# A perceiver layer with a routed feed-forward on one core: K's weights in halves ahead of x, POOL's roots ahead of its splits, two experts' rows by one-hot, and the first w2 splits earlier

## The chip, the cores and the metric

The kernel runs on one core of a Trainium2 chip. The core has a matrix engine (TensorE, PE in the profile), VectorE (DVE), ScalarE (ACT), GpSimd (POOL) and SyncE (SP), which issues most DMAs. Sixteen DMA engines move data between DRAM and the on-chip memories, SBUF and PSUM. The metric is device time in microseconds (us) of one execution.

## The reference

Four images n of 128 tokens and 512 channels (x) pass through three steps, each with a residual; each step's input is layer-normalised.

1. Cross attention. Q comes from x, K and V from a context of 2048 rows per image, with 16 heads of 32 channels. The softmax runs over the queries, not over the context rows.
2. Local attention inside groups of 64 tokens, with 16 heads. Its output is written out in head order and read back in token order.
3. A mixture of 8 experts. A router with 8 logits picks one expert per token. The token's result is relu(x W1 + b1) W2 + b2, times the chosen probability.

```python
sm = softmax(einsum('nlhd,nshd->nlhs', q, k) / sqrt(D), axis=1)
x = x + einsum('nlhs,nshd->nlhd', sm, v).reshape(N, L, H * D) @ Wo + bo
...
expert = argmax(softmax(tokens @ Wr + br), axis=-1)
h = relu(einsum('td,edh->teh', tokens, W1) + b1[None])
y = einsum('teh,ehd->ted', h, W2) + b2[None]          # the chosen e is taken, times max_prob
```

All inputs and outputs are float32.

## The kernel before, in words

The program is written engine by engine. Each engine has its own instruction list in a fixed order, and semaphores join them; no scheduler changes the order. An instruction that waits holds back everything behind it on its engine.

Large matrix products run in a fast format (fp32r). Each operand is split into a high part (a copy) and a low part (raw minus high), and three products are added (high by high, high by low, low by high). So every weight and every context block needs two instructions before TensorE can use it: a copy (`wk_hi`, `ctx_hi`, `w2_hi`) and a subtraction (`wk_lo`, `ctx_lo`, `w2_low`). Small products (Q, scores, transposes, the experts' first layer) are plain float32.

**Start.** SP loads x of image 0, then K's weights `wk` whole, then context block 0, then Q's and V's weights and the rest. VectorE normalises x, and POOL computes the inverse root for it (`inverse_root`, L391). VectorE splits `wk` by column halves and `wv` whole (`split_weights`, L667 and L668). ScalarE makes `ctx_hi` (L525), POOL makes `ctx_lo` (`split_low`, L399). TensorE transposes x (L1049), projects K for block 0 (L1081, 48 matmuls of 128x256), makes Q (L1057), projects V (L1119, 24 matmuls of 128x512), and then scores the first tile (L1137).

**Batches.** An image's 2048 context rows are 16 tiles t. In a step TensorE computes the scores of tile t, a piece of the K or V projection of later blocks, and the weighted sum of tile t-1 (L1164). VectorE takes the maxima (L703), ScalarE the exponentials (L515), POOL scales V (`scale_v`, L413), and in every second step it also makes one `ctx_lo`. Into these steps other work is woven at fixed places: in image 0 the norms and Q of images 1 to 3 (`AT_NORM`) and the splits of the output weights (`AT_HIGH` on VectorE, `AT_LOW` on POOL); in images 1 to 3 the local attention of the image before (`local`). POOL's step t meets VectorE's step t+1, since `scale_v` of t waits for sums that VectorE takes one step later.

**Router and last image.** After the last tile nothing is left to overlap with: `local_last` runs the last image's local attention alone, with idle matmuls (on the identity, results unused) in TensorE's gaps. The weights of experts 0, 1 and 2 are loaded meanwhile. The heads go to DRAM and come back (`mixed`). During that pause `route_first` computes the routing of images 0 to 2, and a one-hot matrix `hot` (L884) with which TensorE gathers and transposes expert 0's rows (`gather`, L1336). POOL scatters all token rows into a slot table in DRAM (L467); the rows of the other experts are read back from there (`xs`) and transposed on TensorE (L1375).

**Experts.** For each k TensorE does `up` (L1386, 32 matmuls) and `down` (L1402, 24 matmuls); the order is up(0), down(0), up(1), transposes for 2, down(1), up(2) and so on. `down(0)` carries the transposes of expert 1's rows in its middle. ScalarE makes `w2_hi` of the next expert (`split_w2`, L593) and the high part of the hidden layer (L601); VectorE makes `w2_low` (L994), takes y (L1003, L1004), and makes a plan for over-full experts once (`make_plan`). `w2_hi` has two buffers, placed over `wo_sb` and what follows it. The third buffer of w1 and w2 comes round again: the loads of expert 3 and later wait for hidden and y of three experts before. Expert k's w2 load is issued after y of expert k-3.

## Time and profile before

| | us |
|---|---|
| median of 3 runs | 791.17 (787.79 to 792.24) |
| the profiled execution | 789.49 |
| its span (first to last instruction) | 787.7 |
| TensorE busy | 745.2 (95%) |
| VectorE busy | 451.6 (57%) |
| ScalarE busy | 456.3 (58%) |
| POOL busy | 183.5 (23%) |

Between the span and the execution's time lie 1.8 us. A busy share is an average over stages: TensorE is at 95%, and what is not busy, or runs at the lower of its two clocks, lies in the start (0 to 28.6 us), in one stretch of the first batch, and from 588 us on. In the timeline a row is a run of equal instructions; the bracket at its end says how long the engine stood idle before it and what released it. A float32 matmul shows as two records (x64 for 32 matmuls), and an fp32r matmul as one. A matmul's own duration includes the pipeline's depth, so the pace is read from start to start.

### The profile page before, as it was taken

To read this page: it belongs to the slowest core of one execution; us is meant where nothing else is said; L and a number is where in the kernel's file an instruction comes from. 1 tells how busy PE (TensorE), PEld (TensorE's weight loads), DVE (VectorE), ACT (ScalarE), POOL (GpSimd) and SP (SyncE) were. 2 spreads that over 40 slices of the span, in tenths; PEclk is the share of its full clock that TensorE was granted. 3 is DMA by queue.
4 is the path that set the end of the run, shared out by engine and by line. 5 is a ranking of instruction groups with operands and counts; after the bars stand their busy time and mean duration, and the time that the engine had idled before them with its cause. 6 is when DMAs were issued, how large, how long until landed. Compare 5 with 4: busy or idle time off the path is not lost.

```text
span 787.7 us, 19263 instructions
## 1 busy us (share of the span) xinstructions
PE 745.2 (95%) x7662; PEld 623.7 (79%) x7662; DVE 451.6 (57%) x825; ACT 456.3 (58%) x2155; POOL 183.5 (23%) x145
## 2 busy tenths in 40 slices
PE   4999989999999999999999999999997788999996
PEld 4888877788878877787878778887886677888985
DVE  6456555456466555646655455666543346858784
ACT  1468647776477778646777875577766122332420
POOL 4124226522122323202332222222211020010000
PEclk9999999999999999999999999999999988999999
DMA  9520002423032413111431511040002987799930
GB/s 331 201 99 29 28 27 61 115 70 108 1 89 75 135 37 100 55 55 53 110 91 46 135 55 55 2 120 17 1 2 77 385 288 153 278 376 393 397 117 13
DMA packets 42156, 94.17 MB, mean 120 GB/s; under 512 B 13007, under 2 KB 13007, under 8 KB 42065
## 3 DMA queue, kind: packets, MB, share of 16 engines
q1 hardware_dynamic: 40768, 89.77, 34.7%
q0 software_dynamic: 1296, 3.15, 1.9%
q8 instruction: 61, 1.00, 0.6%
q14 instruction: 31, 0.25, 0.1%
HBM read 71.90 MB, written 22.32 MB: 120 GB/s over the span
## 4 chain that ended last, share of the span: by engine, by line
PE 71%; DVE 4%; DMA 4%; ACT 4%; issue 3%; POOL 1%; SPq 0%; POOLq 0%; ACTq 0%; DVEq 0%
PE ps_proj L1100 19%; PE ps_proj L1119 18%; PE ps_s L1137 8%; PE ps_pv L1164 7%; PE ps_s L1386 5%; PE ps_pv L1402 5%; PE ps_m L1244 4%; ACT e_sb L515 3%; DMA b<-in_b 2%; DMA slots<-x_row,slot_i 1%; PE ps_m L1224 1%; DVE s L768 1%; PE ps_m L1233 1%; DVE nm L767 1%; DMA xs<-slots 1%
## 5 line engine op out<-in xcount | busy, mean ns | idle before, releaser
L515 ACT ACTIVATE e_sb<-ps_s,nmax 128x128 f32<-128x128 f32 x1012 | 354.3, 402 | 165.4 <-DVE nmax L703 165.4
L515 ACT ACTIVATION_READ_ACCUMULATOR e_sb<-ps_s,nmax 128x1 f32 x1012 | 245.1, 242 | 0.0
L703 DVE TENSOR_REDUCE nmax<-ps_s 128x4 f32<-128x512 f32 x253 | 157.2, 684 | 68.1 <-PE ps_s L1137 68.1
L413 POOL TENSOR_TENSOR v_scaled<-v_raw,rz 128x512 f32<-128x512 f32 x64 | 68.0, 1063 | 419.2 <-issue 241.6
L1119 PE MATMUL ps_proj<-wv_hi,ctx_hi 128*128 128x512 f32 x256 | 103.2, 403 | 0.0
L1119 PE MATMUL ps_proj<-wv_hi,ctx_lo 128*128 128x512 f32 x256 | 99.9, 390 | 0.0
L1119 PE MATMUL ps_proj<-wv_lo,ctx_hi 128*128 128x512 f32 x256 | 99.9, 390 | 0.0
L1100 PE MATMUL ps_proj<-ctx_hi,wk_hi 128*128 128x512 f32 x240 | 96.9, 404 | 1.2 <-POOL ctx_lo L399 1.2
L1100 PE MATMUL ps_proj<-ctx_lo,wk_hi 128*128 128x512 f32 x240 | 93.7, 390 | 0.0
L1100 PE MATMUL ps_proj<-ctx_hi,wk_lo 128*128 128x512 f32 x240 | 93.7, 390 | 0.0
L687 DVE TENSOR_SCALAR kt<-ps_proj,bk_col 128x512 f32<-128x512 f32 x60 | 45.0, 751 | 66.0 <-PE ps_proj L1100 65.9
L399 POOL TENSOR_TENSOR ctx_lo<-ctx_raw,ctx_hi 128x1024 fp32r<-128x1024 f32 x32 | 77.9, 2435 | 9.6 <-ACT ctx_hi L525 9.6
L1137 PE MATMUL ps_s<-qf,kt 32*128 32x128 f32 x2016 | 74.9, 285 | 4.9 <-DVE kt L687 2.1
L1137 PEld LDWEIGHTS ps_s<-qf,kt 32*128 32x128 f32 x2016 | 63.9, 188 | 17.7 <-issue 16.7
L694 DVE TENSOR_TENSOR v_raw<-ps_proj,bv_row 128x512 f32<-128x512 f32 x64 | 43.6, 689 | 52.4 <-PE ps_proj L1119 52.1
L1164 PE MATMUL ps_pv<-e_sb,v_scaled 128*32 128x128 f32 x2048 | 69.2, 276 | 2.6 <-POOL v_scaled L413 2.6
L1164 PEld LDWEIGHTS ps_pv<-e_sb,v_scaled 128*32 128x32 f32 x2048 | 52.1, 110 | 24.5 <-issue 20.1
L1386 PEld LDWEIGHTS ps_s<-xs_t,w 128*128 128x128 f32 x576 | 65.6, 192 | 1.1 <-DVE xs_t L971 0.4
L1386 PE MATMUL ps_s<-xs_t,w 128*128 128x128 f32 x576 | 65.9, 275 | 0.2 <-DVE xs_t L971 0.2
L593 ACT ACTIVATE w_hi<-w 128x2048 fp32r<-128x2048 f32 x18 | 33.4, 1902 | 42.6 <-DMA b<-in_b 33.3
L1119 PEld LDWEIGHTS ps_proj<-wv_hi,ctx_hi 128*128 128x128 f32 x256 | 48.2, 188 | 11.9
L1119 PEld LDWEIGHTS ps_proj<-wv_hi,ctx_lo 128*128 128x128 f32 x256 | 48.1, 188 | 10.4
(177 smaller groups left out, 963.9 us busy)
## 6 DMA issues: line engine op xcount, KB each, us to landing
w<-in_w SPq DMA_DIRECT2D x18, 2048.0 KB, 10.1
slots<-x_row SPq DMA_DIRECT2D x32, 513.0 KB, 7.1
ctx_raw<-in_ctx_t SPq DMA_DIRECT2D x32, 512.0 KB, 4.3
xs<-slots SPq DMA_DIRECT2D x9, 513.0 KB, 6.2
wqkv<-in_wqkv_t SPq DMA_DIRECT2D x1, 3072.0 KB, 15.2
b<-in_b SPq DMA_DIRECT2D x9, 256.0 KB, 12.5
wkv_raw<-in_wk SPq DMA_DIRECT2D x1, 1024.0 KB, 5.5
wq_sb<-in_wq SPq DMA_DIRECT2D x1, 1024.0 KB, 7.5
```

Source lines behind the costliest of these rows:

```text
L399: nc.gpsimd.tensor_tensor(out=ctx_lo[:, b % RING, :], in0=ctx_raw[:, b % RING, :], in1=ctx_hi[:, b % RING, :].bitcast(F32), op=ALU.subtrac ...
L413: nc.gpsimd.tensor_tensor(out=v_scaled[:, t % 2, :].rearrange("p (h d) -> p h d", d=DH), in0=v_raw[:, t % 4, :].rearrange("p (h d) -> p h ...
L515: last = nc.scalar.activation(e_sb[:, t % 2, h * L:(h + 1) * L], banks[k][:, g, :], ACT.Exp, bias=nmax[:, t % 2, h:h + 1], scale=1.0, accu ...
L687: nc.vector.tensor_scalar(kt[:, pair % 2, m, :], ps_proj[i][:, :], bk_col[:, m:m + 1], None, ALU.add).then_inc(k_ready, 1)
L694: nc.vector.tensor_tensor(v_raw[:, t % 4, :], ps_proj[t % 2][:, :], bv_row[:, :], ALU.add).then_inc(v_ready, 1)
L703: nc.vector.tensor_reduce(nmax[:, t % 2, :].rearrange("p (g k) -> p k g", k=G)[:, k, :], banks[k][:, :, :], AX, ALU.max, negate=True).then ...
L1100: last = mm(ps_proj[i][:, :].rearrange("p (b s) -> p b s", b=2), w[:, c, cols], z[:, both, rows], start=k == 0, stop=k == 3 * C - 1)
L1119: last = mm(ps_proj[i][:, :], z[:, b % RING, rows], w[:, c, :], start=k == 0, stop=k == 3 * C - 1)
L1137: last = mm(ps_s[k][:, g, :], kt[r, pair % 2, g, rows], qf[r, g, queries], start=True, stop=True, skip_group_check=True)
L1164: last = mm(ps_pv[DH * k:DH * (k + 1), g, :], v_scaled[:, t % 2, h * DH:(h + 1) * DH], e_sb[:, t % 2, h * L:(h + 1) * L], start=t == 0 and ...
L1386: last = mm(ps_s[2 * banks + half][:, j, :], w1_sb[s][:, c, cols], xs_t[:, c, :], start=c == 0, stop=c == C - 1, skip_group_check=True)
L1402: last = mm(y_bank, h[:, j, :], w[:, j, :], start=j == i == 0, stop=j == J - 1 and i == 2)
```

## The change

Five edits, in the order of the program.

1. **Loads and order at the start.** `wk` arrives in two column halves (the host lays them out so that each is contiguous in DRAM). SP's order is now wk half 0, context block 0, wk half 1, x of image 0, then as before. `bv_row` gets a semaphore of its own. TensorE first runs 16 idle matmuls, then projects K, and transposes x after that. VectorE splits wk half 0, makes `ctx_lo` of block 0 (`first_low`, formerly POOL's), splits wk half 1, and then normalises x. ScalarE makes V's high part in two pieces, VectorE the low part in two (`wv_low`). POOL's memsets go behind its splits of blocks 1 and 2.
2. **POOL's order in the batches.** In a step the inverse root stands ahead of `split_low`, and the weights' low parts behind it. The places of the weight splits move from steps 6, 7, 8, 9 to 2, 4, 6, 10 (VectorE) and from 7, 8, 10, 11 to 3, 5, 7, 11 (POOL).
3. **Rows of experts 0 and 1 by one-hot.** `hot` is two matrices, one for each expert; `gather(1, ...)` writes into a score bank. Expert 1's rows no longer come by DRAM and transposes; the transposes in the middle of `down(0)` are gone, and a gather of 4 matmuls stands in front of it.
4. **w2 splits.** `w2_hi` now lies over `wqkv` and `wo_sb`, so ScalarE can split w2 of experts 0 and 1 once the last local output is done (`o2_done`), ahead of `take_x2`. VectorE makes the halves of `w2_low` of expert 0 before and after the last norm, and those of expert 1 after `xs_t` of expert 0 and of expert 1.
5. **Idle matmuls.** Between the last image's parts their counts go from 11, 5, 6, 2, 5, 3, 2 to 13, 5, 3, 2, 4, 2, 2.

```diff
-        w2_hi = [place(f"w2_hi{i}", [P, J, D], F32R, at["wo_sb"] + i * 4 * J * D) for i in range(2)]
+        w2_hi = [place(f"w2_hi{i}", [P, J, D], F32R, at["wqkv"] + i * 4 * J * D) for i in range(2)]
...
-        AT_HIGH, AT_LOW = (6, 7, 8, 9), (7, 8, 10, 11)
+        AT_HIGH, AT_LOW = (2, 4, 6, 10), (3, 5, 7, 11)
...
+            def load_wk(half):
+                cols = slice(half * D // 2, (half + 1) * D // 2)
+                sp.dma_start(wkv_raw[:, 0, :, cols], wk[half]).then_inc(wk_in[half], 16)
+            load_wk(0)
...
             load_ctx(0, 0)
+            load_wk(1)
+            sp.dma_start(home(0), x[0]).then_inc(x0_in, 16)
             sp.dma_start(bq_col[:, :], bq).then_inc(consts_in, 16)
             sp.dma_start(bk_col[:, :], bk).then_inc(consts_in, 16)
             sp.dma_start(wq_sb[:, :, :], wq.rearrange("(c p) n -> p c n", p=P)).then_inc(wq_in, 16)
             sp.dma_start(wkv_raw[:, 1], wv.rearrange("(c p) n -> p c n", p=P)).then_inc(wv_in, 16)
             load_ctx(0, 1)
-            sp.dma_start(bv_row[:, :], bv.partition_broadcast(P)).then_inc(consts_in, 16)
+            sp.dma_start(bv_row[:, :], bv.partition_broadcast(P)).then_inc(bv_in, 16)
             sp.dma_start(home(slice(1, NB)), x[1:NB].rearrange("n t d -> t n d")).then_inc(x_in, 16)
...
                     scale_v(n, t)
+                    if first < 0 and t in (AT_WO // 2 - 1, AT_X2_IN // 2 - 1):
+                        inverse_root(2 * n + NB - 2 + (t > 0))
+                    if first == 0 and 2 * t + 2 in AT_NORM:
+                        inverse_root(AT_NORM[2 * t + 2])
+                    split_low(*split_behind(n, t)) if split_behind(n, t) else None
                     if first == 0 and t in AT_LOW:
                         weight_low(AT_LOW.index(t))
-                    split_low(*split_behind(n, t)) if split_behind(n, t) else None
-                    if first < 0 and t in (AT_WO // 2 - 1, AT_X2_IN // 2 - 1):
-                        inverse_root(2 * n + NB - 2 + (t > 0))
...
-                    if first == 0 and 2 * t + 2 in AT_NORM:
-                        inverse_root(AT_NORM[2 * t + 2])
...
+            pool.wait_ge(ctx_split, 1)
+            split_low(0, 1)
+            split_low(0, 2)
             nc.gpsimd.memset(x_row[:, NB - 1, 0:AT_TOKEN], 0.0)
             nc.gpsimd.memset(x_row[:, NB - 1, AT_TOKEN:AT_HOME], 2.0).then_inc(zeroed, 1)
             nc.gpsimd.memset(v2d[:, :, :, :], 0.0).then_inc(v2_zeroed, 1)
-            split_low(0, 1)
-            split_low(0, 2)
             batch(0, 0)
...
             split_high(0, 0)
+            act.wait_ge(wv_in, 16)
+            for i in range(2):
+                some = slice(2 * i, 2 * i + 2)
+                nc.scalar.activation(wv_hi[:, some, :], wkv_raw[:, 1, some, :], ACT.Copy).then_inc(wv_high, 1)
             split_high(0, 1)
             split_high(0, 2)
...
+            act.wait_ge(lg_ready, 1)
+            nc.scalar.activation(r_b[:, 0:NB - 1, :], r_a[:, 0:NB - 1, :], ACT.Exp).then_inc(lg_ready, 1)
+            act.wait_ge(o2_done, NB)
+            split_w2(0)
+            split_w2(1)
+            take_x2(NB - 1)
...
-            act.wait_ge(x1n_ready, 2 * NB)
-            split_w2(0)
...
             act.wait_ge(lg_ready, 3)
...
-            act.wait_ge(scattered, NB * 16)
-            split_w2(1)
...
+            def split_wk(part):
+                dve.wait_ge(wk_in[part], 16)
+                cols = slice(part * D // 2, (part + 1) * D // 2)
+                link(nc.vector.tensor_copy(wk_hi[:, :, cols], wkv_raw[:, 0, :, cols]))
+                nc.vector.tensor_tensor(wk_lo[:, :, cols], wkv_raw[:, 0, :, cols], wk_hi[:, :, cols].bitcast(F32),
+                                        ALU.subtract).then_inc(wkv_split, 1)
...
+            def wv_low(i):
+                some = slice(2 * i, 2 * i + 2)
+                dve.wait_ge(wv_high, i + 1)
+                nc.vector.tensor_tensor(wv_lo[:, some, :], wkv_raw[:, 1, some, :], wv_hi[:, some, :].bitcast(F32),
+                                        ALU.subtract).then_inc(wkv_split, 1)
...
+            def first_low():
+                dve.wait_ge(ctx_high, 1)
+                nc.vector.tensor_tensor(ctx_lo[:, 0, :], ctx_raw[:, 0, :], ctx_hi[:, 0, :].bitcast(F32), ALU.subtract
+                                        ).then_inc(ctx_split, 1)
...
                 route_first()
-                for place in (AT_X2_IN, AT_LG):
-                    local(n, place)
+                low_w2(0, 0)
+                local(n, AT_X2_IN)
+                low_w2(0, 1)
+                local(n, AT_LG)
...
+            split_wk(0)
+            first_low()
+            split_wk(1)
             dve.wait_ge(x0_in, 16)
             norm(home(0), 0, xn_ready)
-            split_weights(0, wk_in, wk_hi, wk_lo, 2)
+            dve.wait_ge(consts_in, 2 * 16)
+            take_k_block(0)
             take_xt(0)
-            split_weights(1, wv_in, wv_hi, wv_lo, 1)
-            dve.wait_ge(consts_in, 3 * 16)
-            take_k_block(0)
+            wv_low(0)
+            wv_low(1)
+            dve.wait_ge(bv_in, 16)
...
+                for e in range(2):
+                    for n in range(some):
+                        last = one_hot(e, n)
+                    last.then_inc(hot_ready, 1)
...
+            for e in range(2):
+                one_hot(e, some).then_inc(hot_ready, 1)
...
+                source = chosen_rows[k] if isinstance(k, int) and k < 2 else ps_m4
...
                     low_hidden(0, 1)
-                    make_plan()
                 if k <= E:
                     take_x(k)
                 if k == 0:
-                    low_w2(0)
+                    low_w2(1, 0)
+                if k == 1:
+                    low_w2(1, 1)
+                    make_plan()
                 if k > 1:
                     low_hidden(k - 1, 1)
                 if k:
-                    if k <= E:
-                        low_w2(k)
+                    if 1 < k <= E:
+                        low_w2(k, 0)
+                        low_w2(k, 1)
...
+            idle_matmuls(16, ps_m)
+            project_k_block(0)
             transpose_xn(0)
-            project_k_block(0)
             make_q(0)
             project_v(0, 0)
...
+                        last = mm((ps_proj[1][:, c * P:(c + 1) * P], ps_s[2][:, c, :])[e], rows[:, c * P:(c + 1) * P],
+                                  hot[e][:, n, :], start=n == c == 0, stop=n == NB - 1, skip_group_check=True)
...
-                idle_matmuls(11, pv_idle)
+                idle_matmuls(13, pv_idle)
                 route_first()
                 idle_matmuls(5, pv_idle)
-                gather(range(n), 1)
-                idle_matmuls(6, pv_idle)
+                gather(0, range(n), 1)
+                gather(1, range(n), 2)
+                idle_matmuls(3, pv_idle)
                 local(n, AT_X2)
                 idle_matmuls(2, pv_idle)
                 local(n, AT_LG)
-                idle_matmuls(5, pv_idle)
+                idle_matmuls(4, pv_idle)
...
-            idle_matmuls(3, pv_idle)
-            gather(range(NB - 1, NB), 2).then_inc(xst_done, 1)
+            idle_matmuls(2, pv_idle)
+            gather(0, range(NB - 1, NB), 3).then_inc(xst_done, 1)
             idle_matmuls(2, pv_idle)
...
                 for j in range(J):
-                    if j == J // 2 and between is not None:
-                        between()
...
                 if k == 1:
-                    down(0, lambda: transpose_x(1, 1, xs_in[1], 16))
-                elif k:
+                    gather(1, range(NB - 1, NB), 4).then_inc(xst_done, 1)
+                if k:
                     down(k - 1)
```

VectorE's list at the start of the program, before; `ps_proj` holds K's products, `kt` is K with its bias:

```order
L629 BN_STATS stats<-x_row 128x6
L630 MEMSET var_eps 128x1
L631 BN_AGGR mv<-stats 128x2
L632 TENSOR_TENSOR var_eps<-mv,var_eps 128x1
L634 TENSOR_SCALAR xn<-x_row,mv,rstd 128x512
L667 CAST wk_hi<-wkv_raw 128x4x256
L668 TENSOR_TENSOR wk_lo<-wkv_raw,wk_hi 128x4x256
L667 CAST wk_hi<-wkv_raw 128x4x256
L668 TENSOR_TENSOR wk_lo<-wkv_raw,wk_hi 128x4x256
L641 COPY xn_t<-ps_m 128x512
L667 CAST wv_hi<-wkv_raw 128x2048
L668 TENSOR_TENSOR wv_lo<-wkv_raw,wv_hi 128x2048
```

and of the change:

```order
L676 CAST wk_hi<-wkv_raw 128x4x256
L677 TENSOR_TENSOR wk_lo<-wkv_raw,wk_hi 128x4x256
L690 TENSOR_TENSOR ctx_lo<-ctx_raw,ctx_hi 128x1024
L676 CAST wk_hi<-wkv_raw 128x4x256
L677 TENSOR_TENSOR wk_lo<-wkv_raw,wk_hi 128x4x256
L639 BN_STATS stats<-x_row 128x6
L640 MEMSET var_eps 128x1
L641 BN_AGGR mv<-stats 128x2
L642 TENSOR_TENSOR var_eps<-mv,var_eps 128x1
L644 TENSOR_SCALAR xn<-x_row,mv,rstd 128x512
L697 TENSOR_TENSOR kt<-ps_proj,bk_col 128x2x256 x2
L651 COPY xn_t<-ps_m 128x512
```

The norm's five instructions moved from the head to behind both halves of `wk`, a `ctx_lo` came in between the halves, and `kt` stands ahead of `xn_t`.

POOL's list in the first batch, steps 6 to 8, before; `rstd` is the inverse root for the norm of image 3:

```order
L413 TENSOR_TENSOR v_scaled<-v_raw,rz 128x512 x2
L399 TENSOR_TENSOR ctx_lo<-ctx_raw,ctx_hi 128x1024
L391 TENSOR_TENSOR rstd<-var_eps,power 128x1
L413 TENSOR_TENSOR v_scaled<-v_raw,rz 128x512
L422 TENSOR_TENSOR wo_low<-wo_sb,wo_hi 128x1024
L413 TENSOR_TENSOR v_scaled<-v_raw,rz 128x512
L422 TENSOR_TENSOR wo_low<-wo_sb,wo_hi 128x1024
L399 TENSOR_TENSOR ctx_lo<-ctx_raw,ctx_hi 128x1024
L413 TENSOR_TENSOR v_scaled<-v_raw,rz 128x512
```

and of the change, the same steps:

```order
L420 TENSOR_TENSOR v_scaled<-v_raw,rz 128x512
L398 TENSOR_TENSOR rstd<-var_eps,power 128x1
L406 TENSOR_TENSOR ctx_lo<-ctx_raw,ctx_hi 128x1024
L420 TENSOR_TENSOR v_scaled<-v_raw,rz 128x512
L429 TENSOR_TENSOR wqkv_low<-wqkv,wv_hi 128x2x512
L420 TENSOR_TENSOR v_scaled<-v_raw,rz 128x512
L406 TENSOR_TENSOR ctx_lo<-ctx_raw,ctx_hi 128x1024
L420 TENSOR_TENSOR v_scaled<-v_raw,rz 128x512
```

`rstd` moved ahead of `ctx_lo` of its step, and the weights' low parts moved to steps that have no `ctx_lo`.

TensorE's list in the middle of `down(0)`, before; `xs_129` holds expert 1's rows read from DRAM, `ps_m` is the bank of the transposes:

```order
L1402 MATMUL ps_pv<-w_hi_116,h_hi 128x512
L1402 MATMUL ps_pv<-w_low_113,h_hi 128x512
L1402 MATMUL ps_pv<-w_hi_116,h_low 128x512
L1375 MATMUL ps_m<-ident,xs_129 128x128 x4
L1402 MATMUL ps_pv<-w_hi_116,h_hi 128x512
L1402 MATMUL ps_pv<-w_low_113,h_hi 128x512
```

and of the change, the end of the router and the start of `down(0)`; `hot_120` is the one-hot matrix of expert 1:

```order
L1081 MATMUL ps_pv<-ident 128x128 x2
L1371 MATMUL ps_proj<-hot_119,xn 128x128 x4
L1081 MATMUL ps_pv<-ident 128x128 x2
L1422 MATMUL ps_s<-xs_t,w_0_107 128x128 x32
L1371 MATMUL ps_s<-hot_120,xn 128x128 x4
L1436 MATMUL ps_pv<-w_hi_116,h_hi 128x512
L1436 MATMUL ps_pv<-w_low_113,h_hi 128x512
L1436 MATMUL ps_pv<-w_hi_116,h_low 128x512
```

The four transposes, and with them the wait for rows from DRAM, are gone from `down(0)`, and a gather stands between `up(0)` and `down(0)`.

## Rows read from the trace of the kernel before

**Rows 1.** windows view, one image of the batches (core, us, busy time by engine, PEclk, DMA share, GB/s)

```profile
159.00:301.00 142.00, 141.21 (x1595) 114.12 (x1598) 81.31 (x144) 101.77 (x526) 37.59 (x27) 1.00 0.26 71
```

**Rows 2.** timeline of TensorE at the start (start us, us, engine line op, [idle before])

```profile
11.60 0.58 PE L1081 MATMUL ps_proj<-ctx_hi,wk_hi 128*128 128x256 f32 x1 [4.58 <-POOL ctx_lo L399]
...
19.29 0.28 PE L1081 MATMUL ps_proj<-ctx_hi,wk_lo 128*128 128x256 f32 x1
...
19.41 3.74 PE L1057 MATMUL ps_m<-xn_t,wq_sb 128*128 128x128 f32 x32
...
22.90 0.47 PE L1119 MATMUL ps_proj<-wv_hi,ctx_hi 128*128 128x512 f32 x1
...
28.56 1.18 PE L1137 MATMUL ps_s<-qf,kt 32*128 32x128 f32 x32
```

**Rows 3.** timeline of VectorE, ScalarE and POOL at the start

```profile
1.64 0.28 POOL L386 TENSOR_SCALAR_AFFINE_SELECT before<-ones 128x128 f32<-128x128 f32 x1
...
3.44 0.69 DVE L629 BATCH_NORM_STATS2 stats<-x_row 128x6 f32<-128x512 f32 x1 [3.44 <-DMA x_row<-in_x]
...
6.72 0.69 DVE L667 CAST wk_hi<-wkv_raw 128x1024 fp32r<-128x1024 f32 x1 [0.93 <-DMA wkv_raw<-in_wk]
...
7.45 1.22 DVE L668 TENSOR_TENSOR wk_lo<-wkv_raw,wk_hi 128x1024 fp32r<-128x1024 f32 x1
...
8.07 1.06 ACT L525 ACTIVATE ctx_hi<-ctx_raw 128x1024 fp32r<-128x1024 f32 x1 [6.03 <-DMA ctx_raw<-in_ctx_t]
...
9.20 2.35 POOL L399 TENSOR_TENSOR ctx_lo<-ctx_raw,ctx_hi 128x1024 fp32r<-128x1024 f32 x1 [3.99 <-ACT ctx_hi L525]
...
9.31 3.32 DVE L668 TENSOR_TENSOR wk_lo<-wkv_raw,wk_hi 128x1024 fp32r<-128x1024 f32 x1
...
13.59 1.23 DVE L667 CAST wv_hi<-wkv_raw 128x2048 fp32r<-128x2048 f32 x1 [0.36 <-DMA wkv_raw<-in_wv]
...
14.87 1.06 ACT L525 ACTIVATE ctx_hi<-ctx_raw 128x1024 fp32r<-128x1024 f32 x1 [5.74 <-DMA ctx_raw<-in_ctx_t]
```

**Rows 4.** timeline in the first batch: POOL, VectorE, then TensorE

```profile
96.64 2.39 POOL L399 TENSOR_TENSOR ctx_lo<-ctx_raw,ctx_hi 128x1024 fp32r<-128x1024 f32 x1
...
99.57 0.55 DVE L634 TENSOR_SCALAR xn<-x_row,mv,rstd 128x512 f32<-128x512 f32 x1 [2.87 <-POOL rstd L391]
...
101.53 2.09 PE L1137 MATMUL ps_s<-qf,kt 32*128 32x128 f32 x32 [2.06 <-DVE kt L687]
...
125.71 0.50 PE L1100 MATMUL ps_proj<-ctx_hi,wk_hi 128*128 128x512 f32 x1 [1.18 <-POOL ctx_lo L399]
```

**Rows 5.** timeline around the last image's router and the first experts

```profile
641.32 0.69 DVE L797 TENSOR_TENSOR x_row<-x_row,mixed 128x512 f32<-128x512 f32 x1 [3.65 <-DMA mixed<-local_heads]
...
644.44 1.12 PE L1233 MATMUL ps_m<-ident,xn 128*128 128x128 f32 x4 [2.37 <-DVE xn L634]
...
652.38 1.91 PE L1336 MATMUL ps_proj<-hot,xn 128*128 128x128 f32 x8
...
654.94 4.48 DVE L994 TENSOR_TENSOR w_low<-w,w_hi 128x2048 fp32r<-128x2048 f32 x2
...
655.08 7.41 PE L1386 MATMUL ps_s<-xs_t,w 128*128 128x128 f32 x64 [0.24 <-DVE xs_t L971]
...
668.44 1.12 PE L1375 MATMUL ps_m<-ident,xs 128*128 128x128 f32 x4 [3.18 <-DMA xs<-slots]
...
673.10 7.31 PE L1386 MATMUL ps_s<-xs_t,w 128*128 128x128 f32 x64
```

**Rows 6.** windows view in the router's stretch

```profile
646.00:649.00 3.00, 3.00 (x15) 2.87 (x15) 0.71 (x4) 3.00 (x3) 2.32 (x3) 0.50 1.05 396
```

**Rows 7.** timeline of the fifth expert's w2: its issue, ScalarE, TensorE

```profile
689.21 0.38 SPq L330 DMA_DIRECT2D w<-in_w  x1
...
705.04 3.71 ACT L593 ACTIVATE w_hi<-w 128x2048 fp32r<-128x2048 f32 x2 [9.43 <-DMA b<-in_b]
...
710.14 0.47 PE L1402 MATMUL ps_pv<-w_hi,h_hi 128*128 128x512 f32 x1 [2.87 <-DVE h_low L986]
```

72 lines of the change are left out of this document (27 added, 45 removed).

## The prediction

> **What bounds the kernel now.** I read the windows view by stage first. In the window of one image's batches the reader is to see TensorE busy for 141.21 of 142 us at full clock [rows 1]. That stage is TensorE's own work, and no order on another engine can give more than 0.8 us there. What can be won lies outside, so I then read the timeline of each engine where TensorE idles or is slow. At the start it waits 4.58 us for POOL's `ctx_lo` and begins K at 11.60 [rows 2]. In the first batch it waits 2.06 us behind a late inverse root and 1.18 us for a late `ctx_lo` [rows 4]. In the router's stretch it waits 2.37 us for the last norm and then runs at the lower of its two levels, 1.2 GHz (granted 0.50) [rows 5, 6]. In `down(0)` it waits 3.18 us for rows read from DRAM [rows 5]. Later it waits 2.87 us once, behind a w2 that lands late [rows 7]. The numbers below are times in the profiled execution, which took 789.49 us.
>
> **The start.** The loads end after the same bytes in another order. From x (3.44) to `wk` (6.72) 1 MB took 3.28 us, and block 0 of 512 KB then took 1.35 [rows 3]. The first half of `wk` is 256 KB more than x was: it lands between 4.1 and 5.1, I take 4.7; block 0 follows at 6.05, the second half at 7.4, and x at 8.07, where the old order ended. ScalarE needs 1.06 for `ctx_hi` (7.1), VectorE 1.22 for `ctx_lo` (8.4), where POOL needed 2.35 and began at 9.20 [rows 3]. The first `wk` half (0.69 + 1.22) is done before that, the second at 10.3. The masks are ready at 1.92 [rows 3]. The 16 idle matmuls take 0.22 each at the higher level (32 in the 7.15 us from `up(0)`'s start, the first of 64 records of 7.41) and up to 0.48 at the lower (4 in 1.91) [rows 5], so they end between 5.5 and 9.6; I take 8, since the K projection of before also began at half pace. They hide under the loads. K starts at 8.4. Its 48 matmuls took 7.81 us from 11.60 to 19.41, the last ones 0.12 apart [rows 2]; at that pace all take 5.8, so K ends at 14.2. The norm (2.4, the 3.12 from 641.32 to 644.44 less the 0.69 of the addition in front [rows 5]) ends at 12.7 and is hidden. Then come `kt` and `xn_t`, 0.69 each, after K: Q starts at 15.8 and needs its 3.49 (19.41 to 22.90 [rows 2]): 19.3.
>
> V needs `wv_lo`. `wv` has landed at 13.59 as before [rows 3]; ScalarE's two halves end at 15.7, and its `ctx_hi` of block 1 (landed by 14.87 [rows 3]) at 16.8. VectorE's first half of `wv_low` runs from 15.8 to 17.0. POOL asks for `ctx_lo` of block 1 in that time, so I take it to go first, and VectorE's second half to wait for it: 17.0 + 2.35 + 1.22 = 20.6. The pattern is that of 9.31, where the same subtraction took 3.32 instead of 1.22 because POOL's had begun at 9.20 [rows 3]. V starts at 20.6 instead of 22.90: **2.3 us**. Bounds: 4.0 (VectorE goes first, Q sets V's start at 19.3, and K starts a little sooner) and 0.5 (the idle matmuls end at 9.6, and K takes its old 7.8 us). POOL's memsets and the later `bv_row` have nothing waiting; x's other loads keep their place.
>
> **The first batch.** POOL's inverse root stands ahead of the `ctx_lo` of 2.39 us [rows 4], so `xn` comes at 97.2 instead of 99.57, and `kt` as much sooner; TensorE's 2.06 us wait is used up. With it goes the lower clock behind it: the 16 score matmuls took 2.09 us there and 1.18 at 28.56 [rows 2, 4], 0.9 more. The 1.18 us at 125.71 came from a weight's low part ahead of a `ctx_lo`; these now stand in steps without one. Together **4.1 us**, bounds 2.0 and 5.0. VectorE's weight copies move; one still stands right behind a Q, at step 2 instead of 8, and can hold the maxima by its 0.69 us as before: zero, bounds 0.7 either way. In images 1 to 3 the root ahead of the split makes POOL wait for VectorE, and the split is done later, but its reader is a step away: zero.
>
> **The router.** The heads come back at 641.32 as before. VectorE idles 3.65 us there [rows 5]. Into this go three one-hots of 128x128 (less than the 0.69 of a 128x512) and half a `w2_low`, 2.24 (4.48 for two). They fit. TensorE gets 12 gather matmuls and 3 idle ones for 6 idle ones: 9 more at 0.22 are 2.0 of its 2.37 us wait. So it reaches the transposes at 644.44 after 0.4 us of idleness, and I expect the higher clock to hold. Between 644.44 and `up(0)` at 655.08 stand 4 transposes, 4 logit matmuls, 2 counts, 4 gathers and 12 idle ones, all at the lower level but the last. The gather alone (1.91) would take 0.95; transposes (1.12), logits and counts win 1.6 by the same halving, and the idle ones, two fewer and no longer late, 0.7: 3.2, bounds 0.5 and 4.0. VectorE puts the second half of `w2_low` (2.24) behind the norm: 644.4 to 646.65, just before the logits are there (646.8): hidden with 0.2 us to spare.
>
> **The first experts.** From `up(0)`'s end (655.08 + 7.15 = 662.2) to `up(1)` at 673.10 lie 10.9 us [rows 5]. `down(0)` is 24 matmuls of 128x512, 5.66 us at full pace (22.90 to 28.56 [rows 2]); the rest was the 3.18 us wait, the transposes, and the lower clock after it. What comes is a gather of 4 matmuls, 0.9. Gain 4.3, so **7.5** in this stage with the router. Both halves of expert 0's `w2_low` are ready early, and expert 1's are split over two pauses. What is late next is w2 of expert 4. Its load was issued at 689.21, behind y of expert 1, and had landed at 705.04, 15.8 us later [rows 7]. ScalarE stood before it with the hidden layer's split queued behind, VectorE waited for that, and TensorE lost 2.87. y of expert 1 moves by the whole gain and the landing with it, so the wait stays. y of expert 0 now waits for the plan and half a `w2_low`, and moves by about 1 us less; the load of w1 ahead of that w2 hangs on its store. I add 0.5 us: **7.0 us**, bounds 2.0 and 10.4 (the wait gone as well).
>
> **The sum** is 789.49 - 2.3 - 4.1 - 7.0 = 776.1. The profiled execution lies 1.7 us below the median of 791.17 and 1.7 above the fastest run, so I leave it there and say 776.
>
> The row at 9.31 bears on VectorE's second half of `w2_low` too: at 644.4 POOL begins its scatters. [...]
>
> **Rivals.**
> A, a lock in the router: the half at 644.4 is held as at 9.31, by 3.32 - 1.22 = 2.1 us. The logits behind it on VectorE then come 1.9 us late: 778. For it: 0.2 us of slack. Against: the scatters are short.
> B, the clock falls all the same: after 643 TensorE has short work between waits (the expected idle pieces add to some 3 us of the 8 before `up(0)`). The 2.5 us of halving are lost: 778.5.
> C, the weights' stream: the experts' loads begin at the same time, now needed 7 us sooner. If the landing at 705.04 moves by half as much as the need, the wait grows by 3.5: 779.5.
> D, the reorder in the batch does not do what it says: `kt` is late for another reason (VectorE's own chain) and 3 of the 4.1 us stay: 779.
> E, slower than before: VectorE takes y of expert 0 only when that expert's rows have come from the slot table, and the hidden layer of expert 1 is queued behind. They come after all four scatters; the first transposes on such rows stood at 668.44 [rows 5]. I expect VectorE there at 667.8, so now it has no slack. Each us later costs one; past 681 the whole gain is gone, and the kernel is above 791. For it: POOL's scatters meet two more VectorE subtractions. Against: it would need 14 us.
>
> **Chances.** Forecast 0.55 (own range 772.5 to 778), A 0.12, B 0.12, C 0.08, D 0.08, E 0.01, and 0.04 for better than 772 (the wait of 2.87 gone). Range 770.5 to 781. It takes in A to D; left out are the bounds of all three terms at once. 0.5% is 4 us, about what can be told from no change here: faster 0.96, same 0.03, slower 0.01.
>
> **What would show it.** K's first matmul at 8.4 and V's at 20.6; no idle TensorE behind `kt` near 100 us, nor for `ctx_lo` near 124; a granted clock near 1.00 from 640 to 650 (less the 6 us of shift); no wait in `down(0)`; one wait near 700 behind a w2. I am wrong if V starts past 22, if the router's clock stays at 0.50, or if waits of more than 4 us stand among the experts.

## The result, and the profile after

The changed kernel takes 781.28 us (median of 4 runs, 780.46 to 783.05). The kernel before took 790.29 in the runs beside it (4 runs, 787.79 to 792.24). The ratio is 0.989, with a 95% interval from 0.986 to 0.993. The forecast was 776 with a range from 770.5 to 781, so the change is faster as expected, but it lies just above the range, and its gain is about 9 us where 14 were forecast. The profiled execution took 780.85 us (span 779.1) against 789.49 before (787.7): 8.6 us less.

I compare the two profiles by the place at which the same piece of work starts. "Ahead" is how much earlier it starts than before.

| place | before | after | ahead |
|---|---|---|---|
| first scores | 28.56 | 25.62 | 2.9 |
| ScalarE takes image 0's attention output | 180.4 | 176.5 | 3.9 |
| the same for the last image | 604.9 | 601.0 | 3.9 |
| last store of heads issued | 633.14 | 627.59 | 5.5 |
| heads back, VectorE adds them | 641.32 | 637.45 | 3.9 |
| `up(0)` | 655.08 | 649.57 | 5.5 |
| `up(1)` | 673.10 | 663.26 | 9.8 |
| expert 4's w2 used | 710.14 | 699.97 | 10.2 |
| end of the span | 787.7 | 779.1 | 8.6 |

Three steps of this table were not in the forecast: the batch adds 1.0 where 4.1 was expected, 1.6 won in the last image's local attention is lost again at the heads, and 1.6 is lost behind the last wait.

The start. The timeline of TensorE after:

```profile
1.98 6.57 PE L1081 MATMUL ps_m<-ident 128*128 128x128 f32 x32 [1.98 <-POOL before L393]
8.98 0.39 PE L1120 MATMUL ps_proj<-ctx_hi,wk_hi 128*128 128x256 f32 x1 [0.44 <-DVE ctx_lo L690]
...
14.84 0.60 PE L1088 MATMUL ps_m<-ident,xn 128*128 128x128 f32 x4
16.38 3.84 PE L1096 MATMUL ps_m<-xn_t,wq_sb 128*128 128x128 f32 x32 [0.95 <-DVE xn_t L651]
19.98 0.48 PE L1158 MATMUL ps_proj<-wv_hi,ctx_hi 128*128 128x512 f32 x1
...
25.62 1.17 PE L1176 MATMUL ps_s<-qf,kt 32*128 32x128 f32 x32
```

K begins at 8.98 at full pace and V at 19.98 instead of 22.90 [rows 2]. The timelines of VectorE and POOL show the order in which they shared the work on V:

```profile
5.36 0.69 DVE L676 CAST wk_hi<-wkv_raw 128x1024 fp32r<-128x1024 f32 x1 [5.36 <-DMA wkv_raw<-in_wk]
...
7.71 1.22 DVE L690 TENSOR_TENSOR ctx_lo<-ctx_raw,ctx_hi 128x1024 fp32r<-128x1024 f32 x1 [0.39 <-ACT ctx_hi L532]
...
16.24 2.35 DVE L684 TENSOR_TENSOR wv_lo<-wkv_raw,wv_hi 128x1024 fp32r<-128x1024 f32 x2
```

```profile
17.62 3.20 POOL L406 TENSOR_TENSOR ctx_lo<-ctx_raw,ctx_hi 128x1024 fp32r<-128x1024 f32 x1 [5.15 <-ACT ctx_hi L532]
```

VectorE's two `wv_low` go through in 2.35 together, and POOL's `ctx_lo`, asked for in the middle of them, takes 3.20 instead of the 2.35 of [rows 3]. One of the two waits, as forecast, but it is POOL: VectorE's second half was already running when POOL's split began.

The first batch. VectorE, POOL and TensorE after, answering to [rows 4]:

```profile
94.93 2.59 DVE L644 TENSOR_SCALAR xn<-x_row,mv,rstd 128x512 f32<-128x512 f32 x1 [0.66 <-POOL rstd L398]
97.44 1.40 DVE L709 TENSOR_SCALAR kt<-ps_proj,bk_col 128x512 f32<-128x512 f32 x2
```

```profile
94.34 0.55 POOL L398 TENSOR_TENSOR rstd<-var_eps,power 128x1 f32<-128x1 f32 x1
94.86 2.38 POOL L406 TENSOR_TENSOR ctx_lo<-ctx_raw,ctx_hi 128x1024 fp32r<-128x1024 f32 x1
```

```profile
98.94 1.27 PE L1176 MATMUL ps_s<-qf,kt 32*128 32x128 f32 x32 [1.90 <-DVE kt L709]
```

The root is at 94.34 instead of 98.98, and `xn` starts at once. But it takes 2.59 us where it took 0.55, and ends at 97.5. Shifted by the start's 2.9 us, the old one ended at 97.2. TensorE still waits 1.90 us for `kt`. POOL's split of 2.38 us began at 94.86, 0.07 before `xn`, and the two end within 0.3 us of each other. The granted clock fell behind the wait, and not only the scores paid for it: V's matmuls behind them stand at half pace too. The windows view of the next 5 us, of the change and of run g, which has the same code up to there and kept the clock:

```profile
98.90:103.90 5.00, 4.96 (x44) 4.20 (x45) 3.19 (x6) 2.86 (x17) 0.87 (x1) 0.66 0.00 0
```

```profile
98.90:103.90 5.00, 4.92 (x51) 4.28 (x52) 3.58 (x7) 2.90 (x17) 0.92 (x1) 1.00 0.00 0
```

From the first scores to ScalarE's taking of image 0's output it is 151.8 us before, 150.9 in the change and 149.3 in g. So the clock at this place is worth 1.6 us.

The heads' trip through DRAM, from SyncE's queue:

```profile
618.84 0.43 SPq L333 DMA_DIRECT2D w<-in_w  x1
...
627.59 0.38 SPq L291 DMA_DIRECT2D local_heads<-o  x1
634.62 0.33 SPq L294 DMA_DIRECT2D mixed<-local_heads  x1
```

From the store's issue to the read's, which waits for the store's landing, 7.03 us go by. Before it was 5.31 (from 633.14 to 638.45), and in the DMA view after the median of the four images, from issue to landing, is 3.2. The heads' earlier departure by 1.6 us is lost here. The w in the first row is 2 MB of expert 2's w1, issued at 618.84 (622.72 before, 3.9 later). From that issue to the read of the heads it is 15.8 us in the change and 15.7 before, and 15.7 to 16.0 in six of the eight runs below that keep this order (16.9 and 17.3 in c and f): the heads' return hangs on the issue of those weights rather than on that of the store.

The router. TensorE's timeline and the windows view, answering to [rows 5, 6]:

```profile
640.57 0.66 PE L1272 MATMUL ps_m<-ident,xn 128*128 128x128 f32 x4 [2.03 <-DVE xn L644]
...
641.91 1.27 PE L1303 MATMUL ps_m<-wr_sb,xn_t 128*128 128x8 f32 x8 [0.24 <-ACT xn_t L561]
643.04 2.05 PE L1081 MATMUL ps_pv<-ident 128*128 128x128 f32 x8
...
646.74 2.04 PE L1371 MATMUL ps_proj<-hot,xn 128*128 128x128 f32 x8
...
656.81 1.06 PE L1371 MATMUL ps_s<-hot,xn 128*128 128x128 f32 x8
...
663.26 0.94 PE L1422 MATMUL ps_s<-xs_t,w 128*128 128x128 f32 x7
```

```profile
643.00:646.00 3.00, 3.00 (x15) 3.00 (x16) 2.02 (x11) 0.21 (x1) 2.12 (x3) 0.50 1.14 383
...
646.00:649.00 3.00, 3.00 (x14) 2.79 (x14) 0.99 (x5) 0.00 (x0) 0.97 (x1) 0.50 1.35 122
```

The idle time ahead of the transposes is 2.03 us, not the 0.4 forecast. The transposes and most of the logits still run at the higher clock (0.66 and 1.27 us; at that clock throughout, the logits take 1.06, as in g), and then the granted clock is 0.50 again: the last gather takes 2.04. `down(0)` has lost its wait, and `up(1)` follows the gather and 24 matmuls directly. The wait for expert 4's w2 has stayed (2.87 before [rows 7]), and so has the long time of its load:

```profile
699.97 0.47 PE L1436 MATMUL ps_pv<-w_hi,h_hi 128*128 128x512 f32 x1 [2.70 <-DVE h_low L1025]
```

```profile
694.87 3.71 ACT L600 ACTIVATE w_hi<-w 128x2048 fp32r<-128x2048 f32 x2 [9.27 <-DMA b<-in_b]
```

```profile
700.00:703.00 3.00, 3.00 (x9) 2.33 (x10) 2.90 (x7) 0.63 (x1) 0.00 (x0) 0.61 1.06 388
```

The last row is the stretch behind that wait. Its granted clock is 0.61, where the windows view of the kernel before has 1.00 from 710 to 720. This is where 1.6 us went at the end. It is the profile before that is the exception: over 690 to 710 us the granted clock is 1.00 there, and 0.83 or 0.91 in all ten other profiles that have a wait of 1.8 to 3.2 us for this w2.

### The profile page after: what moved, and what is told of

Read it like the earlier page. It is cut to its first block, busy times and chain, and to the rows that moved or that the text cites. A ratio compares the mean times of both kernels' runs of the same rounds, so it can differ in the third digit from the quotient of the medians.

```text
span 779.1 us, 19379 instructions
## 1 busy us (share of the span) xinstructions
PE 748.9 (96%) x7716; PEld 627.0 (80%) x7716; DVE 458.3 (59%) x830; ACT 458.5 (59%) x2157; POOL 181.5 (23%) x144
## 4 chain that ended last, share of the span: by engine, by line
PE 74%; DVE 5%; ACT 3%; issue 3%; DMA 2%; POOL 0%; POOLq 0%; SPq 0%; ACTq 0%; DVEq 0%
PE ps_proj L1158 20%; PE ps_proj L1139 18%; PE ps_s L1176 8%; PE ps_pv L1203 7%; PE ps_s L1422 6%; PE ps_pv L1436 5%; PE ps_m L1283 4%; ACT e_sb L522 2%; DMA b<-in_b 2%; PE ps_m L1263 1%; DVE s L790 1%; DVE nm L789 1%; PE ps_m L1272 1%; DVE w_low L919 1%; PE ps_m L1303 1%
## 5 line engine op out<-in xcount | busy, mean ns | idle before, releaser
L1176 PEld LDWEIGHTS ps_s<-qf,kt 32*128 32x128 f32 x2016 | 63.1, 186 | 17.8 <-issue 16.9
L406 POOL TENSOR_TENSOR ctx_lo<-ctx_raw,ctx_hi 128x1024 fp32r<-128x1024 f32 x31 | 75.0, 2419 | 8.3 <-ACT ctx_hi L532 8.3
```

Of the source, the lines that this page charges most:

```text
L406: nc.gpsimd.tensor_tensor(out=ctx_lo[:, b % RING, :], in0=ctx_raw[:, b % RING, :], in1=ctx_hi[:, b % RING, :].bitcast(F32), op=ALU.subtrac ...
L1176: last = mm(ps_s[k][:, g, :], kt[r, pair % 2, g, rows], qf[r, g, queries], start=True, stop=True, skip_group_check=True)
```

## The experiments

The times of twelve runs, each against the kernel before on the same chip. The medians of before lie between 789.05 and 790.78, so ratios are the safer comparison between runs. A profile is one execution of each; what its rows say of the clock holds for that execution.

| run | median us | ratio, 95% interval |
|---|---|---|
| the change | 781.28 | 0.989 [0.986, 0.993] |
| a, POOL waits for `xn` | 779.03 | 0.986 [0.981, 0.991] |
| b, root behind the split | 782.41 | 0.990 [0.986, 0.993] |
| c, old places of the weights' splits | 781.87 | 0.990 [0.987, 0.993] |
| d, heads' store ahead of w1 | 777.59 | 0.984 [0.980, 0.988] |
| e, a and d together | 774.34 | 0.980 [0.978, 0.982] |
| f, the start alone | 784.86 | 0.994 [0.992, 0.996] |
| g, more idle matmuls in the router | 778.70 | 0.987 [0.983, 0.990] |
| h, router and first experts alone | 784.75 | 0.994 [0.991, 0.997] |
| i, the batches' part alone | 787.66 | 0.997 [0.995, 1.000] |
| j, e with idle matmuls in the last image | 775.66 | 0.981 [0.978, 0.985] |
| k, no idle matmuls at the start | 784.70 | 0.993 [0.990, 0.995] |
| l, e with expert 3's w1 issued first | 781.71 | 0.989 [0.987, 0.992] |

**a. Is `xn` slow because of POOL's split?**

```diff
                     if first == 0 and 2 * t + 2 in AT_NORM:
                         inverse_root(AT_NORM[2 * t + 2])
+                        pool.wait_ge(xn_ready, AT_NORM[2 * t + 2] + 1)
```

> The changed kernel, but in the first batch POOL waits for xn behind each root before it starts the next context split. Theory (port): in the changed kernel VectorE's xn took 2.59 us instead of 0.55 because POOL's 2.38 us split began 0.07 us before it and the two share a port; so the 2.04 us that the earlier root gave were lost again. Then xn takes 0.55 here, kt is there before the scores, TensorE's 1.90 us wait near 98.9 is gone, its scores behind it keep the higher clock, and the time is 2.0 to 2.5 us below the changed kernel's 781.3: 779. Rival (chain): xn's duration has another cause or kt is late by VectorE's own queue; the wait of 1.9 near 98.9 stays and the time is 781.3.

VectorE's and TensorE's rows in that kernel:

```profile
94.72 0.55 DVE L645 TENSOR_SCALAR xn<-x_row,mv,rstd 128x512 f32<-128x512 f32 x1 [0.67 <-POOL rstd L398]
```

```profile
96.85 1.17 PE L1177 MATMUL ps_s<-qf,kt 32*128 32x128 f32 x32
```

`xn` takes 0.55, the wait is gone, and ScalarE takes image 0's attention output at 172.9 instead of 176.5: 1.9 us of wait, and the rest is mostly the clock, which holds here. The time, 779.0, is what the port theory gave, though the intervals of a and of the change overlap. The rows decide: only the order against POOL's split was changed. "Port" is the theory's word; what a and b show is that `xn` takes 2.59 beside the split and 0.55 without it.

**b. Does the earlier root gain anything by itself?**

```diff
+                    split_low(*split_behind(n, t)) if split_behind(n, t) else None
                     if first < 0 and t in (AT_WO // 2 - 1, AT_X2_IN // 2 - 1):
...
                         inverse_root(AT_NORM[2 * t + 2])
-                    split_low(*split_behind(n, t)) if split_behind(n, t) else None
```

> The changed kernel with POOL's order of the kernel before: the root behind the context split. Port theory: the root comes 2.4 us later, but xn takes 0.55 again, so kt comes at the same time and the time is within 0.5 us of the changed kernel's 781.3. Rival (the earlier root does gain by itself): 2 us slower, 783.3.

```profile
97.26 0.55 DVE L644 TENSOR_SCALAR xn<-x_row,mv,rstd 128x512 f32<-128x512 f32 x1 [2.88 <-POOL rstd L398]
97.72 1.40 DVE L709 TENSOR_SCALAR kt<-ps_proj,bk_col 128x512 f32<-128x512 f32 x2
```

`xn` waits 2.88 us for the root and then takes 0.55, and `kt` follows at 97.72, where the changed kernel had it at 97.44. TensorE waits 2.05 instead of 1.90. So the earlier root alone gave 0.15 to 0.3 us of 2.06.

**c. Do the places of the weights' splits matter?**

```diff
-        AT_HIGH, AT_LOW = (2, 4, 6, 10), (3, 5, 7, 11)
+        AT_HIGH, AT_LOW = (6, 7, 8, 9), (7, 8, 10, 11)
```

> The changed kernel with the weights' splits at the places of the kernel before (high halves behind steps 6, 7, 8, 9, low ones behind 7, 8, 10, 11). Theory: TensorE's wait of 1.2 us for ctx_lo near 122 comes back and the small waits for e_sb near 61.5 (0.51) and 136.6 (0.58) go, so the time is 0.1 to 0.7 above the changed kernel's: 781.7. Rival (the places carry nothing): no wait for ctx_lo, 781.3. Rival (the places carry what the batch gained): 782.5.

No wait for `ctx_lo` came back, so that half of the theory falls. POOL's context split stands ahead of the weight's split in its step, which c keeps, and that order is enough to lose the 1.18 us of [rows 4]; the forecast had put it down to the new places, and whether they alone would do it no run tested. The other half held: TensorE's waits for `e_sb` add to 1.2 us here and to 1.8 in the change. In time c and the change can't be told apart.

**d. Why does the store of heads take 7 us?**

```diff
-            load_up(2, 2, up_in[2])
             local_heads(NB - 1)
+            load_up(2, 2, up_in[2])
```

> The changed kernel with the last image's store of heads and its read back put on SyncE's queue ahead of the load of expert 2's w1 instead of behind it. Theory (stream): the store took 7.0 us instead of some 3.2 in the other images because 2 MB of weights stood before it on the DMA engines; here it takes about 3.5, mixed lands 3 to 3.5 us earlier (near 634), and as VectorE's half of w2_low (2.28) stands before the next add, 2.5 to 3.5 us of it reach the end: 778.3. Rival (landing): the store takes 7 us whatever stands before it; time 781.3. Rival (late weights): w1 of expert 2 lands late and TensorE waits for it before the third up: 781 to 783.

```profile
628.22 0.38 SPq L291 DMA_DIRECT2D local_heads<-o  x1
631.46 0.33 SPq L294 DMA_DIRECT2D mixed<-local_heads  x1
```

From issue to issue it is 3.24 us, with 2 MB of weights no longer ahead of it. Between the add of the heads and `up(0)` lie 10.83 us, 12.12 in the change. TensorE runs its gather in 1.13, and the third `up` waits for nothing. The gain reaches the end (3.7 us); 1.3 of it is the router's, in which the clock held. This was the largest item that the change left lying.

**e. Are the two independent?** (a's and d's edits together)

> The changed kernel with both edits of the first four runs: POOL waits for xn before the split behind each root of the first batch, and the last store of heads stands ahead of expert 2's w1. If the two are independent, their gains against the changed kernel's 781.3 add: 2.3 (kt's wait and the lower clock behind it) and 3.7 (store 3.2 instead of 7.0 us), 775.3. Rival (the weights' stream takes it back): the experts start so early that TensorE waits longer for the w2 of expert 3 or 4, 777.

774.3: the gains add. This kernel beats both. What it waits for now is new; TensorE's rows:

```profile
680.50 0.47 PE L1437 MATMUL ps_pv<-w_hi,h_hi 128*128 128x512 f32 x1 [1.29 <-DVE h_low L1026]
...
695.21 0.48 PE L1437 MATMUL ps_pv<-w_hi,h_hi 128*128 128x512 f32 x1 [1.34 <-DVE h_low L1026]
```

There is a wait for the w2 of expert 3 and one for that of expert 4, 2.6 us in all. In the change only the second was there, 2.70.

**f, h, i. The three parts by themselves.** f is the kernel before with the new start, h with the new router and first experts, i with `AT_HIGH`, `AT_LOW` and POOL's new order (in all images, not the first alone).

> The kernel before with only the start of the changed one (K's weights by halves, the first context block ahead of x, V's high half on ScalarE, idle matmuls). Theory: the first scores come 2.9 us earlier (at 25.7) as in the changed kernel, and all of it reaches the end: 790.5 - 2.9 = 787.6. Rival (given back): the start's gain is lost at kt's wait near 98 or at the heads' store; 790.

> The kernel before with only the router and first experts' part of the changed one (one-hots and gather of expert 1, w2's splits in the heads' DRAM pause). Theory: router 1.6 (half of the 3.2 forecast, as the clock falls) and the wait of down(0) 4.3, all kept to the end but for up to 0.5: 790.5 - 5.7 = 784.8. Rival (the forecast's size): 7.0, 783.5. Rival (the weights' stream gives it back near 700): 787.

> The kernel before with only the first batch's part of the changed one: the weights' splits at the new steps, and POOL's root and context split ahead of the weights' split. From the runs so far: the wait for ctx_lo near 125 (1.18) goes since the context split now stands before the weights' split; kt's wait near 101.5 stays at 1.9 to 2.1, for xn takes 2.6 us beside the split; small waits for e_sb come (0.6). Net gain 0.5 to 1.0: 790.0. Rival (the forecast): xn 0.55 us, kt's wait gone, 4.1 gained, 786.7.

f gave 5.9 us where 2.9 were expected. In its profile the first scores start at 25.7, and image 0's output is taken at 177.4: 3.0 ahead, as the theory says. The rest of its profile's 5.2 us lies in code that f did not change. Its router needed 11.33 us from the add of the heads to `up(0)` against 13.76 before (granted clock 0.85 there, 0.63 before), and from `up(0)` to `up(1)` it took 15.7 us against 18.0, with a shorter wait for rows (2.20) and no fall of the clock behind it; 0.8 was lost at the heads and 1.5 behind the last wait.

h gave 6.0 where 5.7 were expected, but by another sum, so the match is in part luck. The theory had the router at 1.6, with the clock down. In the profile the clock held, the router took 10.31 us (3.4 less), `down(0)` won 4.3, and the clock took 1.6 back behind the last wait. TensorE's wait for the norm was short in h:

```profile
645.12 0.66 PE L1241 MATMUL ps_m<-ident,xn 128*128 128x128 f32 x4 [0.67 <-DVE xn L634]
```

i gave 1.4 by its medians. In its profile it is 149.6 us from the first scores to image 0's output against 151.8, 2.2 less; 1.6 of that is the clock, which held behind `kt`'s wait. Either is above its theory and well below the 4.1 forecast. The profile has the forecast's error in it:

```profile
98.15 2.59 DVE L633 TENSOR_SCALAR xn<-x_row,mv,rstd 128x512 f32<-128x512 f32 x1 [0.67 <-POOL rstd L391]
```

The parts add to 5.9 + 6.0 + 1.4 = 13.3 by medians and the change gave 9.0. Each part alone has an interval of about 2 us either way, and the profiles of f and h each count the same gain, the router's higher clock. So the sum is not contradicted, but it doesn't prove the parts independent.

**g. Is it the wait that brings the clock down in the router?**

```diff
-                idle_matmuls(3, pv_idle)
+                idle_matmuls(10, pv_idle)
                 local(n, AT_X2)
```

> The changed kernel with 10 idle matmuls instead of 3 ahead of the router's transposes, to fill 1.9 us of TensorE's 2.03 us wait for xn there. Theory (clock): in the changed kernel the granted clock fell to its lower level behind this wait, so the idle matmuls, the counts and the last gather from 643 to 649.6 ran at 1.2 GHz; here it stays at 2.4, the gather takes 1.1 instead of 2.04 us, up(0) starts 1.5 us earlier against the heads' landing, and the time is 779.8. Rival (timing of the fall is not the wait's doing): gather 2.04 again, 781.3 or, if the idle matmuls run late into the transposes, 782.

```profile
639.08 0.66 PE L1272 MATMUL ps_m<-ident,xn 128*128 128x128 f32 x4 [0.49 <-DVE xn L644]
...
640.42 1.06 PE L1303 MATMUL ps_m<-wr_sb,xn_t 128*128 128x8 f32 x8 [0.24 <-ACT xn_t L561]
...
642.66 0.39 PE L1353 MATMUL ps_proj<-oh,before 128*128 128x8 f32 x2 [0.19 <-DVE oh L962]
...
644.37 2.05 PE L1371 MATMUL ps_proj<-hot,xn 128*128 128x128 f32 x8 [0.41 <-DVE hot L912]
```

The wait shrank from 2.03 to 0.49, and logits, idle matmuls and counts ran at the higher clock, but the gather did not (2.05). From the add to `up(0)` it is 11.23 us instead of 12.12: 0.9 of the expected 1.5. The theory is not borne out: with the wait filled the clock fell all the same, only 0.9 us later, in a stretch with short waits (0.24, 0.19, 0.41). e and l show that the wait is not needed for the fall. Neither has a wait for `xn` there, their other waits are alike, and their code is the same up to this place. The last gather in e, then in l:

```profile
642.73 1.13 PE L1372 MATMUL ps_proj<-hot,xn 128*128 128x128 f32 x8 [0.88 <-DVE hot L913]
```

```profile
642.38 2.05 PE L1375 MATMUL ps_proj<-hot,xn 128*128 128x128 f32 x8 [0.66 <-DVE hot L916]
```

In h and f the clock held through the gather behind waits of 0.67 and 1.59 us for the norm. What decides it stays open. g's median is 2.6 us below the change's; in its profile 1.6 of that is the clock that held behind `kt`'s wait, which the edit doesn't touch.

**k. What do the idle matmuls at the start do?** (the line `idle_matmuls(16, ps_m)` taken out)

> The changed kernel without the 16 idle matmuls ahead of the first K matmuls. Theory (clock at the start): TensorE's first work is then K's block, which runs its first microseconds at the lower clock; in the changed kernel it ran at 0.12 us a matmul from 9.0 on. The first scores come 1.5 to 3 us later than 25.7, time 783.5. Rival (hidden): V's matmuls wait for wv_low until 20 anyway, so the first scores come within 0.3 us and the time is 781.3.

784.7, 3.4 above the change by medians and 2.8 by ratios. The theory was right: K's matmuls stand 0.21 us apart until 14.2 us instead of 0.12. The profile's clock column doesn't show it, it reads 1.00. The kernel before is the same in both: its K matmuls stand 0.21 apart until 16.0 us, with the column at 1.00 from 12 to 16.

```profile
9.11 0.55 PE L1120 MATMUL ps_proj<-ctx_hi,wk_hi 128*128 128x256 f32 x1 [9.11 <-DVE ctx_lo L690]
9.46 0.41 PE L1120 MATMUL ps_proj<-ctx_lo,wk_hi 128*128 128x256 f32 x1
9.68 0.41 PE L1120 MATMUL ps_proj<-ctx_hi,wk_lo 128*128 128x256 f32 x1
```

```profile
10.00:15.00 5.00, 5.00 (x28) 5.00 (x28) 2.77 (x7) 0.25 (x1) 0.58 (x1) 1.00 1.05 397
```

The first scores come at 28.1, 2.5 later. Of the start's 2.9 us, then, 2.5 hang on 16 matmuls whose result nobody reads.

**j. Can the clock be held in the last image?** In e, `idle_matmuls(12)` instead of 9 ahead of the transposes, and 2 behind each of transposes, Q and K.

> The kernel with both edits (POOL waits for xn, heads' store ahead; 774.3), and idle matmuls in the last image's local attention: 12 instead of 9 ahead of the transposes of xn, and 2 behind the transposes, the Q and the K matmuls. Theory (clock): there the 32 Q matmuls took 5.46 us at the lower clock in some profiles and 3.84 at the higher one in others; with the waits of 1.12, 0.79 and 0.78 filled they take 3.84 each time, and the mean gains about half of 1.6: 773.5. Rival (in the way): the idle matmuls run into the real ones and cost up to 0.3 each: 774.8.

Q takes 3.84 instead of 5.46, the heads' store leaves 1.6 us sooner after the attention output (26.6 instead of 28.2), and the time is no better: 775.7, 0.981 by ratio where e has 0.980, with intervals that overlap. TensorE's rows say where it went:

```profile
607.73 3.84 PE L1284 MATMUL ps_m<-xn_t,wqkv 128*128 128x128 f32 x32 [0.34 <-DVE xn_t L769]
...
681.97 0.77 PE L1438 MATMUL ps_pv<-w_hi,h_hi 128*128 128x512 f32 x1 [3.10 <-DVE h_low L1026]
...
697.10 0.47 PE L1438 MATMUL ps_pv<-w_hi,h_hi 128*128 128x512 f32 x1 [0.33 <-DVE h_low L1026]
```

The wait for expert 3's w2 has grown from 1.29 to 3.10, and behind it the clock fell, which it did not in e (0.77 us instead of 0.47 for the first matmul). From the first weight load's issue to the first use of that w2 it is 82.2 us in e (598.25 to 680.50), 82.5 in j (599.50) and 81.9 in d (601.69 to 683.55). From 665 to 680 us the DMA engines carry 397 to 402 GB/s in all three. In these kernels the use of that w2 is tied to the weights' stream, not to the router, and what is won ahead of it is waited away. j had a later start as well (first scores at 27.0 against 26.2), of which no edit is the cause.

**l. Can the stream be brought forward?**

```diff
+            sp.wait_ge(ht_ready, 2)
+            load_up(0, 3, up_in[0])
             sp.wait_ge(scattered, NB * 16)
             for k in range(3):
                 load_slots(k, k * CAP, xs_in[k])
```

> The kernel with both edits (774.3), and SyncE issues the load of expert 3's w1 when its buffer is free (when the first up is done, near 652) instead of behind the wait for the scatter and the three loads of rows (656.8). Theory (stream): in that kernel TensorE waits 1.29 and 1.34 us for the w2 of experts 3 and 4, since the DMA engines carry 390 to 410 GB/s from 665 on; 2 MB moved ahead by 4 us bring w2 of expert 3 2 to 4 us sooner, both waits go or shrink to under 0.5, and the time is 772.2. Rival (rows late): the three loads of rows now stand behind 2 MB of weights, land 3 to 4 us later, and y of expert 0 or the transposes near 665 wait for them: 774 to 776. Rival (elsewhere bound): w2 of expert 3 waits for its buffer, not for the stream: 774.3.

```profile
656.59 0.38 SPq L333 DMA_DIRECT2D w<-in_w  x1
...
657.57 1.44 SPq L341 DMA_DIRECT2D xs<-slots  x3
```

```profile
665.53 0.69 DVE L1038 TENSOR_TENSOR y<-ps_pv,b 128x512 f32<-128x512 f32 x1 [3.36 <-DMA xs<-slots]
```

781.7, 7.4 us slower than e by medians, 8.2 by the profiles' spans. The premise was wrong: the buffer is free only at 656.6, when the hidden layer of expert 0 is finished, not at 652. So the load came 0.2 us sooner than in e (656.78). But the three loads of rows, which stood in front of it, now stand behind 2 MB. VectorE waits 3.36 us for expert 0's rows with the second expert's hidden layer queued behind, and TensorE then waits twice for rows (4.0 us together) and 2.5 us for a w2. Part of the loss is the clock. The router took 0.9 more than in e with the fallen clock of above, and behind the waits near 700 TensorE is at the lower level:

```profile
699.00:706.00 7.00, 4.70 (x11) 3.76 (x12) 5.43 (x9) 2.06 (x3) 0.00 (x0) 0.51 1.05 387
```

From the fourth `up` to the fifth it is 20.7 us in l and 14.7 in e; the waits explain 3.6 of these 6.0, and the rest, some 2.4 by subtraction, is left to the clock. The rival "rows late" names what went wrong, and its own price is then some 4 to 5 us, where I gave it 1.7 at most.

**The clock from one execution to the next.** The same code up to a place, in different profiles, runs at either clock. TensorE's durations, in us:

| place | at the higher clock | at the lower, in part or whole |
|---|---|---|
| 16 scores behind `kt`'s wait of 1.9 to 2.1 | 1.17 in g, i | 1.27 after, 1.59 d, 1.70 b and c, 1.89 h, 2.06 f, 2.09 before; k (1.17, and V's matmuls behind them at half pace) |
| Q of the last image, behind 0.8 | 3.84 in after, b, c, d, g, i, k (and j, behind 0.3) | 5.4 to 5.5 in before, a, e, f, h, l |
| last gather of the router | 1.13 in d, e, f, h, j | 1.91 to 2.05 in before, after, a, b, c, g, i, k, l |

Up to the router, g is the changed kernel's code, and its attention output comes at 174.9 instead of 176.5. So 1 to 2 us of a profile can be had or lost at each such place with no change of code; runs of one kernel differ by as much (k: 780.9 to 786.8).

## Why the forecast was too good, step by step

**The start** (2.3 forecast, 2.9 measured) was right within its bounds, and two errors in it partly cancelled. `wk`'s first half landed at 5.36, not 4.7, and `ctx_hi` began at 6.62, not 6.05, so K began at 8.98 and not at 8.4. V began at 19.98 and not at 20.6, because VectorE went first: of the two orders I had bounded, the other one came. That the idle matmuls decide K's pace was in the lower bound only; run k prices it at 2.5 us.

**The first batch** (4.1 forecast, 1.0 measured) is where the forecast failed. The step said: "POOL's inverse root stands ahead of the `ctx_lo` of 2.39 us [rows 4], so `xn` comes at 97.2 instead of 99.57, and `kt` as much sooner". The first half is true. `xn` started at 94.93, 4.6 us earlier; 2.9 of that is the start's, so 1.7 where 2.4 were said. The second is not: with the root in front, POOL's split starts at the same moment as VectorE's `xn`, and one holds up the other for 2.04 us. Root ahead of the split or behind it, `kt` comes out the same within 0.3 us (b), and with the split held back it comes early (a). I had used the very row that shows this, the 3.32 at 9.31 [rows 3], for `wv_low`, and had not asked at this step what POOL does next once its root is out. Since `kt` was late, the clock fell again in the profile and its cost stayed as well. The forecast had that cost too small besides: it counted the scores (0.9) and left out V's matmuls behind them, 1.6 in all by g. Rival D named the case (3 of 4.1 stay), for another reason, which is luck in the number. The Trainium skill would have told me: SBUF — State Buffer, "Who interferes with whom", counts `tensor_scalar` among the VectorE instructions that can take the pair of ports shared with POOL, and says that the order of issue decides who is blocked. By that rule the batch's term is 4.1 - 2.1 - 0.9 = 1.1, and the trace agrees with it (1.0): the wait behind `kt` shrank by 0.2, the 1.2 for `ctx_lo` went, and the waits for `e_sb` grew by 0.3. The 1.18 us for `ctx_lo` did go, though by the order in the step and not by the new places alone (c). In a the term is there in full, with the clock's larger share in it: the attention output stands 7.5 us ahead of before (180.4 to 172.9), 3.2 of it the start's (28.56 to 25.4), so 4.3 is the batch's.

**The router** (3.2 forecast, 1.6 measured) had its arithmetic right and its condition wrong, which was "I expect the higher clock to hold". With the clock up it takes 10.3 to 10.8 us (d, e, h, j) instead of 13.76, 2.9 to 3.5 less. In h, where the heads come at their old time, TensorE waits 0.67 us for the norm, near the 0.4 forecast. In the change it waits 2.03, since TensorE arrives 5.5 us ahead and the heads only 3.9. The clock then fell: rival B. That the longer wait brought it down is not shown: with the wait filled it fell in g, and with no wait for the norm at all it held in d, e and j and fell in l. So the cause of the fall stays open. Rival A's lock did not strike VectorE: its two halves of `w2_low` took 2.28 each.

**The heads** were taken as "back at 641.32 as before", that is, as early as the work before them. That holds only while the transfer takes as long. The lower clock that went in the last image (3.84 for Q instead of 5.47; not in the forecast) was worth 1.6, and the store gave it back behind 2 MB of weights (d). Those weights were issued only 3.9 us earlier, the store 5.5.

**The first experts** (4.3 in `down(0)`, less 0.5 for the loads) were right: 4.3 between `up(0)` and `up(1)`, and 0.3 more up to the w2 of expert 4, whose wait stayed at 2.70. VectorE did not wait for expert 0's rows (rival E), though d shows 0.64 and l 3.36 of that very wait: there was as little slack as I said. Rival C did not come in the change; waits behind the stream came in e and j.

**Behind the last wait** the forecast had nothing, and 1.6 us were lost to the clock after a wait of 2.70 that cost none in the profile before at 2.87. The forecast took that profile as its base, and there the clock had held where it fell in all ten others, so this part is a chance of the base and not of the change.

The step that failed is then the batch's "and `kt` as much sooner", 3.1 of the 4.9 us. In sum: +0.6 at the start, -3.1 in the batch, -1.6 in the router, +0.8 at the first experts, -1.6 at the end, and nothing from the last image and the heads: 13.4 - 4.9 = 8.5, the 8.6 of the profiles within rounding.

## What to carry to other kernels

When an instruction is moved ahead on one engine, look at what that engine does right after it, and whether that runs beside the instruction that was waiting (`xn` 2.59 us instead of 0.55 here). A latency taken out of a chain is only won if the next link runs at its old speed. Before forecasting that a transfer starts earlier, read what will stand in the queue before it: one store of 256 KB behind a 2 MB load came back 3.8 us later than without it (7.03 and 3.24), and the kernel without it is 3.7 us faster. A clock that may fall belongs in the range, not in the forecast: on the same code it held in one profile and fell in another, for 0.9 to 1.6 us each time. And a single profile of the kernel before has its own luck in it.

## What the hardware showed that I had not expected

VectorE's `xn` is slow beside POOL's split too, a TENSOR_SCALAR with one large input: 2.59 us instead of 0.55 (and 2.60 in c, 2.59 in d, g, i and k). When VectorE is first, POOL waits (3.20 instead of 2.35 to 2.39). TensorE's first matmuls of 256 columns in k stand 0.21 us apart instead of 0.12, with the granted clock shown as 1.00; behind idle matmuls that is gone. The Trainium skill, TensorE: Matmul & The Clock Gate, "What's actually happening", has an idle engine at 1.2 GHz by default. The half pace in k, and in the kernel before, agrees with that; the profile's column does not show it. And the moment at which the first loads land differs by profile: the first half of `wk` between 5.08 and 5.81 us, the first scores between 25.4 and 27.0.
